# Feed-forward units as products of half-precision parts, with the parts made during self attention

### Which function is being tuned?

```python
gate = jnp.einsum('bsd,ed->bse', x, gate_w) + gate_b
_, idx = jax.lax.top_k(gate, TOP_K)
flat_idx = idx.reshape(-1)
counts = jnp.zeros((E,), dtype=x.dtype).at[flat_idx].add(1.0)
expert_out = jax.nn.relu(jnp.einsum('bsd,ehd->bseh', x, expert_w) + expert_b)
out = jnp.einsum('bseh,e->bsh', expert_out, counts) / flat_idx.size
...
x = x + _L0_attn_ref(_layernorm(x, axis=-1), ...)
x = x + _L0_ffn_ref(_layernorm(x, axis=-1), ...)
x = x + _L1_xattn_ref(_layernorm(x, axis=-1), ctx_1024, ctx_1024, ...)
```

### What was edited?

Each unit becomes three half-precision products for each of the two depths: high by high, high by low and low by high. The high and low parts of the 8 blocks of expert weights and of the 8 tiles of `XT` are made during self attention: ScalarE copies to half precision, GpSimd subtracts. The weights' parts go into the place of the xa0 weights, and then into that of the blocks already split; the activations' parts into unused columns of `pt`. GpSimd splits two pieces in each step of self attention (24 in all, 30 before), four after the tables (three before), and one after each of the first four reciprocal roots of the feed-forward stage; one piece more than before is left for the stages behind.

```diff
@@ -233,6 +233,12 @@
         blocks, keys, turns = q32, k32[:, 0:256], k32[:, 512:1024]
         counts = sb("counts", EXPERTS)
         bec = sb("bec", 2 * EXPERTS)
+        x_pair = [pt[:, o:o + 1024].bitcast(F16).rearrange("p (c n) -> p c n", c=DC) for o in (1024, 3072)]
+
+        def unit_weights(j):
+            own = W["ffn"]["we"][:, j * 512:(j + 1) * 512]
+            out = (arena[:, j * 512:(j + 1) * 512] if j < 4 else W["ffn"]["we"][:, (j - 4) * 512:(j - 3) * 512]).bitcast(F16)
+            return own, out[:, 0:512], out[:, 512:1024]
         top = sb("top", TILES * 8)
         topi = sb("topi", TILES * 8, U32)
         topf = sb("topf", TILES * 8)
@@ -380,6 +386,7 @@
         made = sem("made")
         prep_mm, prep_dve, prep_act = sem("prep_mm"), sem("prep_dve"), sem("prep_act")
         tables, logits_taken = sem("tables"), sem("logits_taken")
+        unit_hi, unit_lo, x_hi, x_lo = sem("unit_hi"), sem("unit_lo"), sem("x_hi"), sem("x_lo")
         turn_tables, d_spread = sem("turn_tables"), sem("d_spread")
 
         block = ctx.enter_context(nc.Block())
@@ -395,8 +402,8 @@
         PREV = {"xa0": "ln", "sa": "xa0", "ffn": "sa", "xa1": "ffn", "ssm": "xa1", "rope": "ssm", "la": "rope"}
         ORDER = ["ln", "xa0", "sa", "ffn", "xa1", "ssm", "rope", "la", "moe"]
         RUN = ORDER
-        SA_PIECES = 2 * INNER_STEPS + 6
-        XA1_PIECES = SA_PIECES + 3
+        SA_PIECES = 2 * INNER_STEPS
+        XA1_PIECES = SA_PIECES + 8
         XA1_STEPS = SEQS + 1
         LA_PIECES = XA1_PIECES + 2 * XA1_STEPS
         LA_EXTRA = 6
@@ -1000,15 +1007,19 @@
                 pe.matmul(M[:, 8:9], W["four"]["sines"], W["ssm"]["a"], start=True, stop=True).then_inc(prep_mm, 1)
                 pe.wait_ge(prep_dve, 2)
                 pe.matmul(M[:, 0:8], ones[:, :], hot2[:, 0:8], start=True, stop=True).then_inc(prep_mm, 1)
-                we = w["we"].rearrange("p (c e h) -> p c e h", c=DC, e=EXPERTS)
 
                 def unit(c, n):
 
                     u, e, hh = 16 * c + n, n // 2, n % 2
+                    if n == 0:
+                        pe.wait_ge(x_lo, 4 * (c + 1))
+                        pe.wait_ge(unit_lo, 8)
                     hold(pe, g["relued"], u - 3)
                     for k in range(DC):
-                        last = pe.matmul(S[:, (u % 4) * 512:(u % 4 + 1) * 512], we[:, k, e, hh * P:(hh + 1) * P],
-                                         XT[:, k, c * CHUNK:(c + 1) * CHUNK], start=k == 0, stop=k == DC - 1)
+                        at = e % 2 * D + hh * P
+                        weights = [part[:, at:at + P] for part in unit_weights(4 * k + e // 2)[1:]]
+                        last = split_product(S[:, (u % 4) * 512:(u % 4 + 1) * 512], weights,
+                                             [part[:, k, c * CHUNK:(c + 1) * CHUNK] for part in x_pair], k == 0, k == DC - 1)
                     last.then_inc(g["expert"].sem, 1)
 
                 def back(i):
@@ -1374,6 +1385,19 @@
                     if live(k, 4, TILES):
                         copy_rows(k - 4)
                         take_high(k - 4)
+                def take_x_high(i):
+                    hold(act, g["xt"], i + 1)
+                    act.activation(x_pair[0][:, :, i * P:(i + 1) * P], XT[:, :, i * P:(i + 1) * P], ACT.Copy).then_inc(x_hi, 1)
+
+                def take_unit_high(j):
+                    if j == 0:
+                        act.wait_ge(*loaded["ffn"])
+                        hold(act, G["xa0"]["projected"], TILES)
+                    if j >= 4:
+                        act.wait_ge(unit_lo, j - 3)
+                    own, hi, _ = unit_weights(j)
+                    act.activation(hi, own, ACT.Copy).then_inc(unit_hi, 1)
+
                 for k in range(INNER_STEPS if st == "sa" else 0):
                     if live(k, 4, TILES):
                         copy_rows(k - 4)
@@ -1381,6 +1405,10 @@
                         copy_probs(k - 2)
                     if live(k, 1, TILES):
                         exps(k - 1, range(HEADS))
+                    if live(k, 4, TILES):
+                        take_x_high(k - 4)
+                    if k < 8:
+                        take_unit_high(k)
 
             if "xa0" in RUN:
                 cross("xa0")
@@ -1627,6 +1655,16 @@
                 g, w, prev = G[st], W[st], G[PREV[st]]
                 pool.wait_ge(*loaded[st])
 
+                def take_unit_low(j):
+                    own, hi, lo = unit_weights(j)
+                    pool.wait_ge(unit_hi, j + 1)
+                    pool.tensor_tensor(lo, own, hi, ALU.subtract).then_inc(unit_lo, 1)
+
+                def take_x_low(i):
+                    pool.wait_ge(x_hi, i + 1)
+                    hi, lo = (part[:, :, i * P:(i + 1) * P] for part in x_pair)
+                    pool.tensor_tensor(lo, XT[:, :, i * P:(i + 1) * P], hi, ALU.subtract).then_inc(x_lo, 1)
+
                 for k in range(INNER_STEPS):
                     if live(k, 0, TILES) and st == "sa":
                         hold(pool, prev["normed"], k + 1)
@@ -1644,14 +1682,19 @@
                         own = row_part(i).bitcast(F16)[:, 0:2 * D]
                         pool.tensor_tensor(own[:, D:], xn[:, :], own[:, 0:D], ALU.subtract).then_inc(g["row_lo"].sem, 1)
                     if st == "sa":
-                        first = 2 * k + min(max(k - 2, 0), 6)
-                        pieces = range(first, first + 2 + (2 <= k < 8))
+                        pieces = range(2 * k, 2 * k + 2)
+                        if live(k, 2, 8):
+                            take_unit_low(k - 2)
+                        if live(k, 5, TILES):
+                            take_x_low(k - 5)
                     else:
                         first = LA_PIECES + k + min(k, LA_EXTRA)
                         pieces = range(first, first + 1 + (k < LA_EXTRA))
                     for c in pieces:
                         split_piece(c % 2, c // 2)
                     chain.restart()
+                if st == "sa":
+                    take_x_low(TILES - 1)
 
             if "xa0" in RUN:
                 cross("xa0")
@@ -1696,12 +1739,14 @@
                 pool.sem_inc(tables, 1)
                 chain.restart()
 
-                for c in range(SA_PIECES, XA1_PIECES):
+                for c in range(SA_PIECES, SA_PIECES + 4):
                     split_piece(c % 2, c // 2)
                 for i in range(TILES):
                     hold(pool, G["ffn"]["rstd"], i)
                     inverse_root(G["ffn"], i, 1, mv_pair[:, 2 * (i % 4) + 1:2 * (i % 4) + 2], "stats", "rstd",
                                  rstd_pair[:, i % 4:i % 4 + 1])
+                    if i < 4:
+                        split_piece(i % 2, (SA_PIECES + 4 + i) // 2)
                     if i in (4, 6):
                         cross("xa1", opening=(i - 4) // 2)
                     chain.restart()
```

### What did one profiled run look like?

The page is one execution under the profiler, slowest core; times in us unless marked ns, Lnnn a source line. Parts: engine busy times, 40 slices in busy tenths (PEclk is TensorE's granted clock), DMA queues, the critical chain, the costliest instruction groups (busy, mean ns, idle before and its releaser), DMA issues.

```text
span 898.4 us, 22545 instructions
## 1 busy us (share of the span) xinstructions
PE 788.5 (88%) x7777; PEld 583.2 (65%) x7777; DVE 533.3 (59%) x1449; ACT 427.7 (48%) x1495; POOL 465.1 (52%) x673
## 2 busy tenths in 40 slices
PE   5899987899979988899998777877789999999996
PEld 4777776788865436677776566766555666665654
DVE  4687877468764445678886575898452432432422
ACT  2777777166543432667576021778313333333322
POOL 5666665347657716987772278364756522121122
PEclk9999999999999999999999989999799999999999
DMA  6244434345554152765543700433285696165112
GB/s 219 55 114 117 143 116 119 100 139 163 162 142 117 47 161 82 199 179 153 145 140 90 281 1 23 121 95 95 81 302 160 179 285 172 24 177 165 19 14 23
DMA packets 67053, 115.00 MB, mean 128 GB/s; under 512 B 6528, under 2 KB 22656, under 8 KB 66944
## 3 DMA queue, kind: packets, MB, share of 16 engines
q1 hardware_dynamic: 60560, 106.29, 38.5%
q0 software_dynamic: 4080, 5.15, 3.5%
q10 hardware_dynamic: 2304, 2.13, 0.9%
HBM read 78.99 MB, written 34.55 MB: 126 GB/s over the span
## 4 chain that ended last, share of the span: by engine, by line
PE 60%; DVE 16%; ACT 10%; issue 6%; POOL 4%; DMA 4%; SPq 0%; POOLq 0%; DVEq 0%; another core or an unknown queue 0%; ACTq 0%
ACT probs L1346 6%; PE ps L1010 6%; PE ps L691 5%; PE ps L1171 5%; PE ps L1173 4%; PE ps L1172 4%; PE ps L707 4%; DVE probs L1876 3%; PE ps L731 2%; PE ps L1195 2%; PE ps L1183 2%; PE ps L589 2%; PE ps L1197 2%; PE ps L1196 2%; PE ps L591 2%
## 5 line engine op out<-in xcount | busy, mean ns | idle before, releaser
L1539 POOL TENSOR_TENSOR piece_out<-piece_in,piece_out 128x512 f16<-128x512 f32 x96 | 113.1, 1178 | 7.7
L1774 POOL DMA_INDIRECT out_x<-vbuf,kbuf x23 | 35.7, 1552 | 148.3 <-ACT vbuf L1463 127.4
L2349 DVE TENSOR_TENSOR probs<-ps,ctx_t 128x512 f32<-128x512 f32 x46 | 29.6, 686 | 126.8 <-PE ps L1173 120.9
L1538 POOL CAST piece_out<-piece_in 128x512 f16<-128x512 f32 x96 | 61.0, 636 | 45.1 <-DMA w_parts<-piece_out 44.4
L691 PE MATMUL ps<-pack_const,probs 128*128 128x128 f32 x512 | 74.4, 278 | 5.4 <-issue 3.1
L1171 PE MATMUL ps<-arena,qbuf 128*128 x184 | 70.1, 381 | 1.3 <-ACT qbuf L1456 0.8
L691 PEld LDWEIGHTS ps<-pack_const,probs 128*128 128x128 f32 x512 | 56.8, 141 | 21.9 <-issue 15.2
L569 PE MATMUL ps<-ones 128*128 128x256 f16 x455 | 61.5, 294 | 10.1 <-DMA pack_const<-in_const 9.5
L1172 PE MATMUL ps<-arena,qbuf 128*128 x184 | 69.8, 380 | 0.0
L1173 PE MATMUL ps<-arena,qbuf 128*128 x184 | 69.8, 379 | 0.0
L1287 ACT ACTIVATE probs<-probs,mx 128x256 f32<-128x256 f32 x128 | 63.1, 498 | 2.1 <-DVE mx L1876 2.1
(11 more groups left out here) (321 smaller groups left out, 2172.8 us busy)
## 6 DMA issues: line engine op xcount, KB each, us to landing
piece_in<-in_w SPq DMA_DIRECT2D x96, 256.0 KB, 3.0
w_parts<-piece_out SPq DMA_DIRECT2D x96, 256.0 KB, 3.3
arena<-w_parts SPq DMA_DIRECT2D x8, 3072.0 KB, 13.2
ctx_t<-in_ctx SPq DMA_DIRECT2D x32, 256.0 KB, 3.0
x_rows<-arena SPq DMA_DIRECT2D x1, 2990.0 KB, 12.1
qbuf<-x_rows ACTq DMA_DIRECT2D x16, 130.0 KB, 3.5
arena<-in_ffn SPq DMA_DIRECT2D x4, 517.0 KB, 4.6
mask_i<-in_mask SPq DMA_DIRECT2D x32, 64.0 KB, 2.9
```

Of the source, the lines that this page charges most:

```text
L1539: pool.tensor_tensor(both[:, PIECE:], src, both[:, 0:PIECE], ALU.subtract).then_inc(piece_split, 1)
```

### How fast was the old version?

| what | value |
|---|---|
| median of 3 runs | 902.65 us (901.63 to 903.59) |
| profiled execution, its own time | 900.25 us |
| its span | 898.4 us |
| mean granted TensorE clock | 0.984 |
| TensorE busy | 788.5 us, 88% of the span |
| VectorE / GpSimd / ScalarE busy | 533.3 / 465.1 / 427.7 us |
| unit products (L1010), PE busy | 56.3 us, 128 records, first 277.1, last 337.9 us |
| ReLU out of PSUM (L1405) | mean 777 ns |
| VectorE's sum (L2131) | mean 723 ns |

### What was predicted before the run?

TensorE was taken to bound the feed-forward stage, with GpSimd becoming the limit halfway. Sum: 902.65 - 5 (stage gain) + 1 (splitting) + 1 (clock), about 899.5 us, range 891 to 904.

### Did it help?

About level: a run takes 0.36% more time than it did.

| | kernel before | changed kernel |
|---|---|---|
| median | 902.79 us (6 runs, 900.5 to 903.84) | 906.6 us (6 runs, 902.65 to 907.71) |
| ratio to before, 95% interval | | 1.0036 (1.002 to 1.0052) |
| profiled execution, its own time | 900.25 us | 907.23 us |
| span of the profiled execution | 898.4 us | 905.4 us |
| mean granted TensorE clock | 0.984 | 0.972 |

The change makes the kernel slower, by 0.4%. The two profiled executions lie 7.0 us apart and the medians 3.8 us: executions of one kernel differ by a few microseconds, the profiled one of before took less than all six timed ones, and that of after is slightly over its median. So the traces say where the time goes, and the medians how much of it there is on average.

What follows compares the result with a forecast made beforehand.

Steps and rivals of the forecast that it cites:

- the 3 us net: Whole kernel: 5 us gained in the feed-forward stage, less 1 us for splitting and 1 us for the clock.
- A unit of six half-precision products takes 1.29 us: Feed-forward stage, TensorE: half-precision products take 1.29 us a unit for 1.72, relieving it of 13.8 us over 32 units.
- ScalarE and VectorE keep up with the products: Feed-forward stage: ScalarE's 777 ns and VectorE's 723 ns a unit stay under the products' 1.29 us.
- GpSimd's tables and four pieces hold the reciprocal root of the first tile back: Feed-forward stage: root near 316.5 us, TensorE idles about 9 us and turns near 317, only 1.5 us earlier.
- the stage gains about 5: Feed-forward stage: of the 13.8 us TensorE is relieved of, about 5 us reach the stage's end.
- three periods of 7.2: Feed-forward stage: the three periods between turns fall from 7.2 to 6.3 us, holding an unshrinking latency of 3.1 us.
- The splitting in self attention is nearly hidden: Self attention: ScalarE's copies fit between its exponentials; about 1 us may be lost near the end, before GpSimd's last root.
- The falling clock costs another 1 us: TensorE's granted clock may fall in the new idle time and cost another 1 us.
- a late second cross attention: Slower case: GpSimd's late tables and row clearing delay second cross attention, low clock eats the rest: 905 us; slower 0.11.

Runs made afterwards that it cites:

- both repairs: Changed kernel with the four pieces before the first reciprocal root moved behind the roots, and nine pieces left for the last stage: 897.86 us, ratio 0.9947.

### Why was the prediction wrong?

The prediction said 899.5 us, faster; the kernel took 906.6 against 902.79 us. **The main cause of the slowdown is a weight piece, not a product.** The last stage's weights are split by GpSimd piece by piece during the stages before it. The change gives GpSimd new work in self attention and in return takes six of these pieces from it there; only five of them find a place in the feed-forward stage, so ten and not nine are left for the last stage. These are on the path there, and there is no gain to pay for the tenth: the feed-forward stage took 67.7 us for 67.6. With one piece put back into the feed-forward stage and nothing else altered the changed kernel took 902.1 us, level with before (ratio 0.9999, 0.9981 to 1.0017), and with the tenth piece alone, in the kernel before with its single-precision products, it took 905.7 us (ratio 1.0033, 1.0015 to 1.0052).

How it costs: GpSimd splits the pieces one after the other, each about 2.8 us with its store, and only then issues the first adding of finished rows to the output (715.5 us for 710.5); SyncE loads the fourth expert's weights only when all pieces are stored (718.7 us for 713.8). Of these 4.9 us the added piece is 2.9; the other 2.0 come from a store of an earlier piece that ended later, for a reason that no run shows. ScalarE can't refill its row buffer, TensorE stands still 4.66 us and then works at half clock, and the last stage takes 240.1 us instead of 232.8. Issuing the adding of rows two pieces earlier cut that wait to 1.06 us, but TensorE then stood still 4.56 us for the weights and the kernel took 907.7 us. Both hang on the same queue. The forecast missed by 7.1 us: the piece put back gave 4.5 by the medians, and the 3 us net that the forecast expected up to the second cross attention came as 0.4 by the traces.

Point by point:

- *A unit of six half-precision products takes 1.29 us where its four single-precision records took 1.72, 13.8 us less over 32 units.* Right. The products come 0.21 to 0.22 us apart, and 0.43 at half clock. The Trainium skill, TensorE: Matmul & The Clock Gate, section "Wait — 56ns, not 53.3ns?", has 215.7 and 426.7 ns for 512 columns at the two clock levels, 2.4 and 1.2 GHz; the trace agrees.
- *ScalarE and VectorE keep up with the products.* Right for the work per unit: 778 and 777 ns.
- *GpSimd's tables and four pieces hold the reciprocal root of the first tile back, so TensorE idles about 9 us before it can turn that tile (transpose it for the next stage); the stage gains about 5.* The wait was where the prediction put it, but the gain in the sum was wrong: it was nothing (67.7 us for 67.6). The root was made at 318.8 us and not 316.5, TensorE stood still 12.35 us and then made its first products at half clock, so the first turn came at 319.33 us, later than the 318.57 of before. Of the 2.3 us at the root, 2.1 were there when the tables ended (307.5 for 305.4). The turns behind it came 8.1, 6.3 and 5.0 us apart, against 7.2, 7.2 and 5.9 before; the prediction had read three periods of 7.2, all falling to 6.3. With the four pieces moved behind the roots the first turn came at 309 us, the second cross attention began 6.8 us earlier, and the kernel took 899.9 us: about half of the 13.8 us had been held there. By the trace the rest is held in the chain of TensorE, ScalarE and VectorE, which no run altered: in that kernel the second and third root were ready 3.5 and 3.8 us before VectorE, behind its sums and statistics, began to use them.
- *The splitting in self attention is nearly hidden, 1 us lost at its end.* No loss is seen: the feed-forward products began at 276.6 us, 277.1 before. But the kernel before with one piece moved, unaltered up to there, began them at 274.5, so 1 us is below what single traces can tell.
- *The falling clock costs another 1 us.* The size was too small: it fell in two places. In the feed-forward stage six products behind the first turn took 2.6 us for 1.3; in the last stage about 2.9 us were lost, in a place that the prediction did not look at. The Trainium skill, TensorE: Matmul & The Clock Gate, section "HAM oscillation — how this bites in real kernels", tells of the same pattern, a pause for data that is paid a second time because the products behind it run at half clock; the windows of 5 us in the last stage agree, at 0.50 and 0.93.
- **The step that failed:** *the sum took everything behind the feed-forward stage as unchanged*, with a late second cross attention as the only risk. That risk did not come; the 905 us given for it is near the measured time by luck. In the traces the last stage took 7.3 us more. The other step that failed is the gain of 5 us above, which came out at nothing. That one piece more was left behind was known from the change, but it got no price; the row to ask was GpSimd's last piece against what its next instruction releases. In the kernel before, that row transfer was issued at 710.5 us, ScalarE had waited 7.15 us for it, and the product that needs ScalarE's copy started 1.3 us behind it: there was room for less than half a piece.

### What carries over to other kernels?

Background work that is shifted between stages has to be counted to its end: the pieces left over go to the last place in the queue, and the question is what the engine releases right behind them. Before a limiting engine is made faster, look which in-order engine must hand it something halfway through the stage; here GpSimd kept TensorE standing for 12 us, and four pieces moved behind one small instruction and its successors gave 6.7 us back. And where one wait falls, look for the next on the same queue before calling it the cause.

### What did the runs show of the hardware?

The cost of a standstill of TensorE depended on more than its length. In the last stage it worked at half clock behind the waits of 4.56, 4.66, 4.71 and 5.99 us (granted clock 0.50 to 0.70 in the stretch of 5 us with most of it), and kept its full clock behind those of 1.32 and 1.95 us. In the feed-forward stage, with the four pieces moved behind the roots, it had fallen to half clock 0.5 us after a wait of 2.38 us (products 0.43 us apart) and kept the full clock after one of 1.90. With both repairs, two waits of 2.17 and 2.24 us differed in the same way: half clock for about 3 us behind the first, none behind the second.

So a delay of the same queue can cost about its own length or nearly twice that: with ten pieces left, the last stage took 235.3 us in the trace where the clock held, and 240.1 to 241.5 in the four where it fell. Whether this makes the spread of the changed kernel's times, 902.05 to 909.55 us, is not shown: with nine pieces left they spread as widely, 897.73 to 905.02 us.
